# A cross-attention and fp4 feed-forward block: every engine's list of parts in another order

## What was changed

Every engine's list of parts is put into another order, and the order of the ring's uses follows TensorE's. Some parts move over the iteration's boundary: for instance `output_product` and `residual` are now the first parts of the next iteration, so their groups' numbers shift by one, and `DEPTH` goes from 8 to 9. Each part's instructions, sizes and semaphores stay what they were. On VectorE `quantise_h(3)` goes from near the end of the iteration to its start, and the steps 2 to 9 of `quantise_x` stand among other neighbours. On TensorE there are now more parts between `down` and `xq_T`. The orders of SyncE and ScalarE, and the rest of TensorE's, are left out below.

```diff
@@ -16,7 +16,7 @@
 HEADS = 16
 BLOCK = 16
 LN_EPS = 1e-5
-DEPTH = 8
+DEPTH = 9
 
 TERMS = 6
 SCORE_ROWS = TERMS * 16
@@ -220,27 +220,27 @@
             return g if 0 <= g < GROUPS else None
 
 
-        RING = [(1, xnT_lo, 1, 1),
+        RING = [(6, gu_act, 8, 2),
+                (5, x1_ready, 1, 1),
+                (1, xnT_lo, 1, 1),
+                (6, gu_read, 4, 2),
                 (6, gu_read, 4, 3),
+                (1, cT_lo, 1, 1),
+                (8, o_ready, 1, 1),
+                (1, qf_ready, 4, 4),
                 (6, gu_act, 8, 6),
-                (1, cT_lo, 1, 1),
+                (7, hqT_lo, 4, 1),
+                (4, attn_ready, 2, 1),
                 (6, gu_read, 4, 4),
-                (1, qf_ready, 4, 4),
-                (8, o_ready, 1, 1),
-                (7, hqT_lo, 4, 1),
                 (7, hqT_lo, 4, 2),
-                (4, attn_ready, 2, 1),
                 (1, kf_ready, 4, 4),
                 (4, attn_ready, 2, 2),
                 (5, xqT_lo, 1, 1),
                 (1, v_ready, 1, 1),
+                (4, aT_lo, 1, 1),
                 (7, hqT_lo, 4, 4),
-                (4, aT_lo, 1, 1),
-                (5, gu_read, 4, 1),
-                (5, gu_act, 8, 2),
-                (4, x1_ready, 1, 1),
-                (5, gu_read, 4, 2)]
-        XNT, GU3, GU4, CT, GU5, QP, DN, HT0, HT1, OT0, KP, OT1, XQT, VP, HT2, AT, GU0, GU1, OP, GU2 = range(20)
+                (5, gu_read, 4, 1)]
+        GU1, OP, XNT, GU2, GU3, CT, DN, QP, GU4, HT0, OT0, GU5, HT1, KP, OT1, XQT, VP, AT, HT2, GU0 = range(20)
         GU_USE = [GU0, GU1, GU2, GU3, GU4, GU5]
         HT_USE = [HT0, HT1, HT2]
...
@@ -480,40 +480,40 @@
                 nc.gpsimd.tensor_tensor(x1[:, r], x1[:, r], bo_t[:].unsqueeze(1).broadcast_to([P, BATCHES, D]), ALU.add).then_inc(xb_ready, 1)
 
             for it in range(ITERS):
-                if (g := group(it, 6)) is not None:
-                    product_C(g, 0)
-                if (g := group(it, 5)) is not None:
-                    block_scale(qx, xq_steps, g)
                 if (g := group(it, 0)) is not None:
                     minus_mean(g, sum1, neg, ln1, ln1_scale)
-                if (g := group(it, 6)) is not None:
-                    product_A(g, 1)
-                if (g := group(it, 6)) is not None:
-                    product_C(g, 1)
-                if (g := group(it, 3)) is not None:
-                    split_max(g, 1)
-                if (g := group(it, 1)) is not None:
-                    split_1(qf, qparts, q_split, g, qf_ready)
+                if (g := group(it, 5)) is not None:
+                    scale_of_squares(g, squares2, var_e2, neg2, rstd2, shift2, ln2, ln2_scale, xn2_ready)
                 if (g := group(it, 0)) is not None:
                     scale_of_squares(g, squares1, var_e, neg, rstd, shift, ln1, ln1_scale, xn_ready)
+                if (g := group(it, 6)) is not None:
+                    product_C(g, 0)
+                if (g := group(it, 5)) is not None:
+                    block_scale(qx, xq_steps, g)
+                if (g := group(it, 3)) is not None:
+                    split_max(g, 1)
+                if (g := group(it, 6)) is not None:
+                    product_A(g, 1)
+                if (g := group(it, 6)) is not None:
+                    product_C(g, 1)
+                if (g := group(it, 1)) is not None:
+                    split_1(qf, qparts, q_split, g, qf_ready)
                 if (g := group(it, 1)) is not None:
                     split_1(kf, kparts, k_split, g, kf_ready)
                 if (g := group(it, 1)) is not None:
                     split_2(qf, qparts, q_split, g)
+                if (g := group(it, 1)) is not None:
+                    split_2(kf, kparts, k_split, g)
                 if (g := group(it, 6)) is not None:
                     block_scale(qh, hq_steps, g)
                 if (g := group(it, 4)) is not None:
                     add_bias(g)
-                if (g := group(it, 1)) is not None:
-                    split_2(kf, kparts, k_split, g)
-                if (g := group(it, 5)) is not None:
-                    product_A(g, 0)
-                if (g := group(it, 4)) is not None:
-                    minus_mean(g, sum2, neg2, ln2, ln2_scale)
                 if (g := group(it, 2)) is not None:
                     split_max(g, 0)
-                if (g := group(it, 4)) is not None:
-                    scale_of_squares(g, squares2, var_e2, neg2, rstd2, shift2, ln2, ln2_scale, xn2_ready)
+                if (g := group(it, 5)) is not None:
+                    product_A(g, 0)
+                if (g := group(it, 4)) is not None:
+                    minus_mean(g, sum2, neg2, ln2, ln2_scale)
...
@@ -808,57 +808,61 @@
 
             for it in range(ITERS):
                 if (g := group(it, 7)) is not None:
+                    quantise_h(g, 3)
+                if (g := group(it, 5)) is not None:
+                    residual(g)
+                if (g := group(it, 3)) is not None:
+                    row_max(g, 2)
+                if (g := group(it, 7)) is not None:
                     quantise_h(g, 4)
-                if (g := group(it, 3)) is not None:
-                    row_max(g, 2)
+                if (g := group(it, 1)) is not None:
+                    low_part(xnT, XNT, xnT_hi, xnT_lo, g)
                 if (g := group(it, 7)) is not None:
                     quantise_h(g, 5)
-                if (g := group(it, 1)) is not None:
-                    low_part(xnT, XNT, xnT_hi, xnT_lo, g)
+                if (g := group(it, 7)) is not None:
+                    quantise_h(g, 6)
+                if (g := group(it, 7)) is not None:
+                    quantise_h(g, 7)
                 if (g := group(it, 6)) is not None:
                     gate_C(g, 0)
-                if (g := group(it, 7)) is not None:
-                    quantise_h(g, 6)
+                if (g := group(it, 3)) is not None:
+                    row_max(g, 3)
                 if (g := group(it, 6)) is not None:
                     gate_A(g, 1)
                 if (g := group(it, 7)) is not None:
-                    quantise_h(g, 7)
-                if (g := group(it, 3)) is not None:
-                    row_max(g, 3)
-                if (g := group(it, 7)) is not None:
                     quantise_h(g, 8)
                 if (g := group(it, 5)) is not None:
                     quantise_x(g, 0)
+                if (g := group(it, 7)) is not None:
+                    quantise_h(g, 9)
                 if (g := group(it, 1)) is not None:
                     low_part(cT, CT, cT_hi, cT_lo, g)
-                if (g := group(it, 7)) is not None:
-                    quantise_h(g, 9)
-                if (g := group(it, 6)) is not None:
-                    gate_C(g, 1)
-                if (g := group(it, 5)) is not None:
-                    quantise_x(g, 2)
                 if (g := group(it, 8)) is not None:
                     result(g)
                 if (g := group(it, 5)) is not None:
+                    quantise_x(g, 2)
+                if (g := group(it, 5)) is not None:
                     quantise_x(g, 3)
                 if (g := group(it, 5)) is not None:
                     quantise_x(g, 4)
+                if (g := group(it, 4)) is not None:
+                    heads(g, 0)
+                if (g := group(it, 7)) is not None:
+                    hidden_low(g, 0)
                 if (g := group(it, 5)) is not None:
                     quantise_x(g, 5)
                 if (g := group(it, 5)) is not None:
                     quantise_x(g, 6)
-                if (g := group(it, 7)) is not None:
-                    hidden_low(g, 0)
                 if (g := group(it, 5)) is not None:
                     quantise_x(g, 7)
+                if (g := group(it, 5)) is not None:
+                    quantise_x(g, 8)
+                if (g := group(it, 6)) is not None:
+                    gate_C(g, 1)
+                if (g := group(it, 5)) is not None:
+                    quantise_x(g, 9)
                 if (g := group(it, 7)) is not None:
                     hidden_low(g, 1)
-                if (g := group(it, 5)) is not None:
-                    quantise_x(g, 8)
-                if (g := group(it, 5)) is not None:
-                    quantise_x(g, 9)
-                if (g := group(it, 4)) is not None:
-                    heads(g, 0)
                 if (g := group(it, 2)) is not None:
                     row_max(g, 0)
                 if (g := group(it, 4)) is not None:
@@ -867,20 +871,16 @@
                     low_part(xqT, XQT, xqT_hi, xqT_lo, g)
                 if (g := group(it, 6)) is not None:
                     quantise_h(g, 0)
-                if (g := group(it, 7)) is not None:
-                    hidden_low(g, 2)
-                if (g := group(it, 4)) is not None:
-                    low_part(aT, AT, aT_hi, aT_lo, g)
```

(246 more changed lines are left out.)

22 lines of the change are left out of this document (2 added, 20 removed).

## What the kernel has to compute

```python
def fp4_quant_dequant(x):            # blocks of 16 along the last dimension
    scale = maximum(max(abs(xb), -1) / 6.0, 1e-12)
    q = _GRID[searchsorted(_MID, abs(xb / scale))] * sign(xb) * scale
x = x + tanh(g_xattn) * attention(layernorm(x), ctx, ctx, W_q, b_q, W_k, b_k, W_v, b_v, W_o, b_o)
xq = fp4_quant_dequant(layernorm(x))
h  = silu(xq @ fp4(w_gate).T) * (xq @ fp4(w_up).T)
x  = x + tanh(g_ffn) * (fp4_quant_dequant(h) @ fp4(w_down).T)
```

## Baseline

| | before |
|---|---|
| device time, median of 3 runs | 2022.59 us (2019.9 to 2023.55) |
| the profiled execution's own time | 2021.09 us |
| its span | 2019.3 us |
| TensorE busy | 1888.7 us (94%) |
| VectorE busy | 1787.1 us (89%) |
| ScalarE busy | 1470.7 us (73%) |
| GpSimd busy | 1179.9 us (58%) |
| mean granted TensorE clock | 0.973 of full speed |

### Profiler output for the unedited kernel

One profiled execution on the slowest core, in us unless ns is written; L12 is line 12 of the kernel. 1 busy time (PEld: TensorE's weight loads), 2 busy tenths in 40 slices (PEclk: granted clock), 3 DMA queues, 4 the chain that ended last, 5 costly groups with the idle time before them and its releaser, 6 DMA issues.

```text
span 2019.3 us, 50508 instructions
## 1 busy us (share of the span) xinstructions
PE 1888.7 (94%) x18232; PEld 1632.6 (81%) x18232; DVE 1787.1 (89%) x2606; ACT 1470.7 (73%) x3861; POOL 1179.9 (58%) x1740
## 2 busy tenths in 40 slices
PE   1568999999999999999999999999999999999996
PEld 1457888888888888888888888888888888888876
DVE  6236999999999999999999999999999999999997
ACT  1567877777877777777778777777777787777652
POOL 2235665666566666656666666666566656666551
PEclk6788999999999999999999999999999999999998
DMA  2465555455545555554555455545555554555300
GB/s 87 102 126 117 116 121 121 119 116 118 126 112 121 119 123 115 119 125 116 117 119 126 109 124 119 126 112 118 125 118 115 119 126 112 123 117 115 80 23 22
DMA packets 206471, 226.33 MB, mean 112 GB/s; under 512 B 27280, under 2 KB 193680, under 8 KB 193936
## 3 DMA queue, kind: packets, MB, share of 16 engines
q1 hardware_dynamic: 199696, 221.53, 48.2%
q10 hardware_dynamic: 6528, 1.57, 0.4%
HBM read 154.34 MB, written 67.11 MB: 110 GB/s over the span
## 4 chain that ended last, share of the span: by engine, by line
PE 71%; DVE 22%; DMA 2%; ACT 2%; issue 2%; SPq 1%; POOL 0%; ACTq 0%; DVEq 0%; POOLq 0%
PE ring L892 49%; PE ring L914 6%; PE s_bank L989 4%; PE st_bank L959 4%; DVE hqT L736 4%; PE pv_bank L977 4%; DVE qx_c L726 3%; DVE x L806 2%; DVE xn L732 2%; DVE xn L719 2%; PE ring L1009 2%; PE ring L932 1%; DVE qx_v L722 1%; DMA qs<-mT 1%; DVE qx_v L728 1%
## 5 line engine op out<-in xcount | busy, mean ns | idle before, releaser
L892 PE MATMUL ring<-wguT,xqT 128*128 128x512 f32 (+1 forms) x2304 | 581.2, 388 | 0.7 <-DVE xqT L736 0.7
L892 PEld LDWEIGHTS ring<-wguT,xqT 128*128 128x128 f32 x2304 | 401.3, 190 | 48.3 <-DVE xqT L736 1.9
L616 ACT ACTIVATE pr<-st_bank 128x512 f32<-128x512 f32 x512 | 307.1, 600 | 149.0 <-PE st_bank L959 147.2
L783 DVE TENSOR_REDUCE mneg<-s_bank 128x8 f32<-128x1024 f32 x256 | 310.1, 1211 | 53.0 <-PE s_bank L989 53.0
L429 POOL TENSOR_SCALAR neg<-sum 128x2 f32<-128x2 f32 x128 | 114.8, 897 | 255.1 <-ACT xn L564 250.5
L892 PE MATMUL ring<-wdT,hqT 128*128 128x256 f32 x1920 | 252.2, 284 | 0.0
L892 PEld LDWEIGHTS ring<-wdT,hqT 128*128 128x128 f32 x1920 | 240.2, 190 | 0.0
L959 PE MATMUL st_bank<-qs,ks 99*128 99x128 bf16 x2048 | 204.1, 222 | 17.5 <-DMA qs<-mT 12.2
L467 POOL TENSOR_TENSOR h<-u,yh 128x512 f32<-128x512 f32 x128 | 170.8, 1335 | 46.0 <-issue 41.9
L959 PEld LDWEIGHTS st_bank<-qs,ks 99*128 99x128 bf16 x2048 | 124.9, 99 | 78.0 <-issue 52.9
L989 PE MATMUL s_bank<-ks,qs 96*128 96x128 bf16 x2048 | 159.4, 221 | 10.3 <-DMA ks<-k_scr 8.5
(11 more groups left out here) (135 smaller groups left out, 4759.3 us busy)
## 6 DMA issues: line engine op xcount, KB each, us to landing
ks<-k_scr SPq DMA_DIRECT2D x384, 128.0 KB, 6.8
q_scr<-qparts SPq DMA_DIRECT2D x384, 64.0 KB
k_scr<-kparts SPq DMA_DIRECT2D x384, 64.0 KB
qs<-q_scr SPq DMA_DIRECT2D x64, 384.0 KB, 4.7
x_in<-in_x_dram SPq DMA_DIRECT2D x64, 256.0 KB, 3.0
c_in<-in_ctx_dram SPq DMA_DIRECT2D x64, 256.0 KB, 2.9
qs<-q_scr SPq DMA_DIRECT2D x64, 256.0 KB, 5.3
x<-in_x_dram SPq DMA_DIRECT2D x64, 256.0 KB, 2.7
```

Source lines behind the costliest of these rows:

```text
L616: nc.scalar.activation(pr[:, n % PR_BUFS], st_bank[:].rearrange("p (h t) -> p h t", h=4), ACT.Exp).then_inc(p_ready, 1)
L783: dve.tensor_reduce(mneg[:, b, 8 * (i % 2):8 * (i % 2) + 8], s_bank[:].rearrange("p j (h t) -> p (j h) t", t=SEQ), AX.X, ALU.max, negate=T ...
L892: ins = pe.matmul(dst, lhs[a][k], rhs[b][k], start=(first and k == 0 and i == 0), stop=(k == n - 1 and i == 2))
```

## Expected

The prediction took TensorE as the bound, busy 296.86 of 300 us; 0.31 + 0.22 = 0.53 us per group over 64 groups, 34 us, off 2022.59 gave about 1990 us, range 1966 to 2024.

## Measured

The kernel now needs 1.2% more time.

The kernel got slower: 2048.38 us (median of 4 runs, 2044.68 to 2050.78) against 2023.07 us of the kernel before in the same comparison (2019.9 to 2023.56). The ratio is 1.0122, with a 95% interval of 1.0100 to 1.0143. The profiled execution has a span of 2046.8 us, with TensorE busy for 1905.9, VectorE for 1751.9, ScalarE for 1466.8 and GpSimd for 1276.0 us of it, and a mean granted clock of 0.971.

The account below looks back on a forecast made before the run.

Parts of the forecast that it names:

- only TensorE's waits can come back: Steady stretch: no instruction is removed, so the gain is limited to TensorE's waits, 3.14 us per 300, about 0.31 per group.
- The same chain: Down product, VectorE's rounding, TensorE's transposition: gets several microseconds more and should cease to bind; the transposition loses 0.22 us.
- 0.31 + 0.22 = 0.53 us per group: TensorE's idle waits (0.31) plus the stretched closing transposition (0.22), given back in each of 64 groups, 34 us.
- up to 0.87 us per group is given back: VectorE's scaling of the hidden block, if GpSimd's work beside it stretches it; claimed to shorten nothing by itself.
- The way to the other side: Fixed-order lists meet waits the old order avoided; TensorE loses 0.3 us more per group, 19 us, giving 2042; slower 0.22.
- Filling and draining: Kernel's start and end: expected about equal, as the extra iteration mostly renumbers parts moved over the boundary.

## Looking back

### Why the prediction was wrong

The forecast was a faster kernel, 1990 us, and the kernel got slower, 2048.4.

- **Main cause.** The new order makes two links meet. GpSimd's second product of gate and up starts just ahead of VectorE's step 4 of the input's rounding and holds it up: 1.40 us in place of 0.43. Behind step 4 in VectorE's list stands the subtraction that reads the hidden block's ring bank (one of the four PSUM banks that TensorE's products take in turn), and TensorE's key product, which the new order of the ring puts onto this bank, waits for it, 0.64 us in 56 of 64 groups. Over the key product's result, ScalarE's list, the layer norm and the gate this wait closes into a loop that sets 29.81 us per group. With GpSimd's product held until step 4 is done, and nothing else changed, step 4 took 0.43 us, the wait was gone, a group took 28.91 us and the kernel 1998.5 us, 1.1% faster than before. With that subtraction moved ahead of step 4 instead, which GpSimd still held up (0.86 us), it took 2000.4 us. Cutting either link is enough.
- **"In the steady stretch the kernel stands at TensorE ... only TensorE's waits can come back".** The forecast took TensorE as the limit and added up what waits it could lose. This held for the kernel before, and for the two repaired ones just named: at 28.89 to 28.91 us per group TensorE is busy for 299 of 300 us. It didn't hold for the kernel after, where TensorE was busy for 292.85 of 300. The step that failed is the one from the old wait's end to a shorter group: its sum put new waits of TensorE at nothing and read only the one chain that had bound before. The runs showed a new wait of 0.64 us per group in a loop that lengthens the group by 0.58 us instead of shortening it by 0.53. The other lists were read for what the change takes away, not for which part now stands just ahead of one that TensorE waits for; that the key product now takes over the bank of the hidden block, and no longer that of the down product, stood in the diff.
- **"The same chain gets several microseconds more, and should cease to bind".** The chain runs from the down product over VectorE's rounding to TensorE's transposition of the rounded input, and the forecast gave it more time. Right: TensorE's wait for the rounded input, 17.9 us in 56 times before, is 3.8 us in 3 times after. Of the parts named one was misread: the key product stood between the two before as well, and what came in is the query product beside two gate products.
- **"0.31 + 0.22 = 0.53 us per group".** This was to come back from TensorE's idle time (0.31) and from the stretched transposition (0.22). The repaired kernels show that both can go, and that the sum was too large: with the subtraction moved ahead, the transposition takes 0.45 us in place of 0.66, and TensorE's idle time is 0.91 us in 300 in place of 3.14 (0.09 per group), yet a group gains only 29.23 - 28.89 = 0.34 us, about 21 us in all. Where the other 0.1 us per group goes stays open.
- **"The scaling of the hidden block takes 2496 ns ... up to 0.87 us per group is given back".** The guess that GpSimd's work stretched it was right: 1606 ns after, where VectorE starts first. Step 6 of the input's rounding also fell, from 1032 to 294 ns. But step 4 rose from 453 to 1260, so one collision was traded for another: of the 106 us that the first two gave back over the kernel, step 4 took 51.6, and VectorE's busy time fell from 1787.1 to 1751.9 us only.
- **The way to the other side** was named ("a late ring bank", "GpSimd's scalars held up by a late part", 2042 us) and is what came, a late ring bank. Its price was set at 0.3 us per group; it cost 29.81 - 29.23 = 0.58 us per group, and 0.92 against the same order without it. The stated range, to 2024 us, left no room for it.
- **Filling and draining.** These were expected to be about equal. 0.58 us in 64 groups would be 37 us, and the kernel lost 25.3 (27.5 between the spans of the two profiled executions). The loop closes only while all stages are at work: up to the key product of the eleventh group the kernel after is 4.7 us ahead (324.87 us against 329.53), over the next 53 groups it loses 31.2, and behind the last key product another 1.0.

### What to carry to other kernels

In a kernel whose engines work through fixed lists, a stretched instruction costs by what stands behind it in its list: 0.97 us at a step that precedes the release of a bank cost 50 us in all, while 0.89 us taken from the scaling of the hidden block did not keep the kernel from getting slower. When two engines hold each other up, moving one of them can trade one collision for another, so look up in the trace which pairs meet now, and what waits behind the loser. And look at all engines' idle time first: when the busiest one has lost busy time and no other is full, look for a loop of waits, and cut it at its cheapest link (here one wait, or one part moved by two places). Not every link is worth the same: with the gate's tanh moved earlier on ScalarE the kernel took 2034.4 us, as VectorE then waited for the layer norm, and with all three repairs together 2011.0, more than with either of the two good ones alone.

### What the runs showed of the hardware

- Some pairs of a VectorE and a GpSimd instruction with operands in SBUF don't share but take turns, in whole instructions, by who starts first. GpSimd's 512-column product took 1.28 us undisturbed, 1.63 behind the last 0.48 us of a VectorE step, and 2.60 behind a scaling of 1.60 us. Not every pair does: in the kernel before, VectorE's maximum over the hidden block (reads SBUF, 1.61 us from 920.29) and GpSimd's splitting of Q (1.17 us from 920.24) ran side by side, both within 1.7 us.
- It isn't only steps with two inputs in SBUF: the single-input steps 4 (uint16, 0.43 us alone, 1.40 beside the product) and 5 (0.28 alone, 0.89) were held up too, and step 6 in the kernel before (1.03 us on average, 0.29 alone).
- Small instructions on GpSimd lose the most in proportion: its block scale of 128x32 elements took 1.62 us at 915.49 in the kernel after, beside a VectorE product of two SBUF inputs that ran from 915.30 to 916.92, and 0.34 us at 907.57 in the kernel before.
